# A delta-rule attention block: first taps a head ahead, strengths broadcast by TensorE, decays kept without pair products

**Profiler page.** The page is one execution under the profiler, slowest core; times in us unless marked ns, Lnnn a source line. Parts: engine busy times, 40 slices in busy tenths (PEclk is TensorE's granted clock), DMA queues, the critical chain, the costliest instruction groups (busy, mean ns, idle before and its releaser), DMA issues.

```text
span 745.4 us, 16363 instructions; the slowest of 8 cores (722.9 to 745.4 us)
## 1 busy us (share of the span) xinstructions
PE 632.5 (85%) x6062; PEld 456.0 (61%) x6062; DVE 509.4 (68%) x1299; ACT 318.7 (43%) x983; POOL 417.8 (56%) x490
## 2 busy tenths in 40 slices
PE   3967787737889999999999999999998979799963
PEld 1433343325667777778778677776676656568653
DVE  3487868574447767757757768767777768756394
ACT  1566666542536554454444445444344433221100
POOL 7175848484267467667677677676384836441000
PEclk8999799976899999999999999999999999999996
DMA  8267999989552363263353242242121210070000
GB/s 251 65 171 221 218 224 207 198 207 339 202 179 92 109 200 114 72 199 123 106 197 111 91 157 86 72 157 80 65 87 58 87 57 2 2 310 3 0 1 7
DMA packets 57315, 95.50 MB, mean 128 GB/s; under 512 B 3570, under 2 KB 38259, under 8 KB 54804
## 3 DMA queue, kind: packets, MB, share of 16 engines
q1 hardware_dynamic: 55220, 90.78, 38.1%
q10 hardware_dynamic: 2016, 3.67, 4.1%
HBM read 65.83 MB, written 27.82 MB: 126 GB/s over the span
## 4 chain that ended last, share of the span: by engine, by line
PE 53%; DVE 10%; issue 4%; ACT 3%; POOL 2%; DVEq 0%; POOLq 0%
PE ps L695 18%; PE ps L690 5%; PE ps L680 4%; PE ps L737 4%; PE ps L701 3%; PE ps L758 2%; PE ps L706 2%; PE ps L719 2%; PE ps L743 2%; DVE p_top L1567 2%; DVE p_zw L1573 2%; DVE p_gp L1027 2%; PE ps L884 1%; ACT p_cols L920 1%; PE ps L1417 1%
## 5 line engine op out<-in xcount | busy, mean ns | idle before, releaser
L1190 POOL TENSOR_TENSOR p_wd<-p_wd,p_rows 128x128 f32<-128x128 f32 (+2 forms) x95 | 107.7, 1133 | 69.1 <-DVE p_wd L1027 69.1
L695 PE MATMUL ps<-p_wd,p_gp 128*128 128x128 f32 x672 | 112.3, 288 | 3.4 <-POOL p_wd L1190 3.4
L920 ACT ACTIVATE p_rows<-ps 128x256 f32<-128x256 f32 x128 | 51.5, 403 | 148.5 <-PE ps L680 148.5
L194 PE MATMUL ps<-p_xT,p_w 128*128 128x512 f32 (+1 forms) x256 | 104.7, 566 | 11.1 <-DVE p_y L271 6.2
L1027 DVE TENSOR_TENSOR p_gp<-ps,keep_mn 128x256 f32<-128x256 f32 x224 | 102.0, 491 | 6.8 <-PE ps L690 6.8
L271 DVE SCALAR_TENSOR_TENSOR p_y<-ps,p_cw,p_y 128x511 f32<-128x511 f32 (+2 forms) x144 | 79.1, 605 | 33.8 <-ACT p_y L218 33.5
L695 PEld LDWEIGHTS ps<-p_wd,p_gp 128*128 128x128 f32 x672 | 89.5, 192 | 17.9 <-issue 9.9
L194 PEld LDWEIGHTS ps<-p_xT,p_w 128*128 128x128 f32 x256 | 49.9, 208 | 68.2 <-issue 51.6
L1190 POOL TENSOR_TENSOR p_state<-p_state,p_decay 128x512 f32<-128x512 f32 x60 | 77.1, 1284 | 6.9 <-DMA p_decay<-scratch_ac 6.9
L1027 DVE TENSOR_TENSOR p_u<-ps,p_ru 128x128 f32<-128x128 f32 x128 | 37.2, 291 | 56.1 <-PE ps L695 54.9
L1190 POOL TENSOR_TENSOR p_ru<-p_rows 128x128 f32<-128x128 f32 x128 | 60.8, 476 | 23.1 <-ACT p_kt L920 22.3
(11 more groups left out here) (191 smaller groups left out, 1283.3 us busy)
## 6 DMA issues: line engine op xcount, KB each, us to landing
p_decay<-scratch_ac SPq DMA_DIRECT2D x15, 1024.0 KB, 5.5
p_w<-wpack SPq DMA_DIRECT2D x16, 512.0 KB, 12.1
p_ia<-scratch_ia SPq DMA_DIRECT2D x14, 512.0 KB, 3.7
p_ke<-scratch_ke SPq DMA_DIRECT2D x14, 512.0 KB, 4.6
scratch_ia<-p_ia SPq DMA_DIRECT2D x3, 2048.0 KB, 24.4
scratch_ke<-p_ke SPq DMA_DIRECT2D x3, 2048.0 KB, 19.2
p_strength<-scratch_beta ACTq DMA_DIRECT2D x14, 256.0 KB, 9.3
p_kk<-scratch_kk SPq DMA_DIRECT2D x14, 256.0 KB, 4.9
```

The costliest lines, as they stand in the source:

```text
L194: mm = nc.tensor.matmul(ps[:, u % BANKS, 0:n], w[hg % 2][:, what, k, hh, :], xT[:, k, lo:S], start=(k == 0), stop=(k == KT - 1))
L695: return nc.tensor.matmul(out, lhsT, rhs, start=False, stop=True, skip_group_check=True)
L920: copy = lambda o, i: nc.scalar.activation(o, i, ACT.Copy)
L1190: mul = lambda o, a, b: nc.gpsimd.tensor_tensor(o, a, b, ALU.mult)
```

**Old kernel.**

- time, median of 3 runs: 743.72 us (741.58 to 758.05)
- the profiled execution's own time: 747.26 us
- its span, slowest core: 745.4 us
- spans of the cores: 722.9 to 745.4 us
- busy: TensorE: 632.5 us (85%)
- busy: VectorE: 509.4 us (68%)
- busy: GpSimd: 417.8 us (56%)
- busy: ScalarE: 318.7 us (43%)
- bytes moved by DMA: 95.50 MB

**Reference program.**

```python
q, k, v = (silu(depthwise_conv4(x @ W.T) + b) for W, b in (q, k, v weights))   # k is scaled by 128 ** -0.5
a    = sigmoid(x @ Wa.T + ba)        # decay of each channel and token
beta = sigmoid(x @ Wb.T + bb)        # strength of each head and token
for each token t:                    # state S: 128 x 128 a head
    err = S @ k[t] - v[t]
    S   = a[t][:, None] * S - (beta[t] * err)[:, None] * k[t][None, :]
    o[t] = S @ q[t]
x = layernorm(x + (layernorm(o) * sigmoid(x @ Wg.T)) @ Wo.T)
x = layernorm(x + ternary_feed_forward_with_top_k(x))
```

**Modification.**

- In the first stage there are six `y` tiles, and ScalarE issues the last taps of keys and values of head h+1 ahead of the SiLUs of head h, and the query tap of h+1 ahead of the query SiLU of h.
- The order of the projections in a group puts the heads 0 and 1 ahead of the four decay projections. ScalarE makes the exponentials after all work of the group's first head; VectorE makes the inverse decays in heads 1 and 2 of a group (before: 0 and 1), and GpSimd their products in head 3 (before: 2).
- A head's strengths (one row of `beta`) are spread over 128 partitions by a matmul against a broadcast column of the identity and a ScalarE copy, and no longer by a store to DRAM and one broadcast DMA a head.
- `ia` loses its second slot: the pair products are not stored or zeroed. GpSimd keeps `j01` and `j23` for its own use in the first stage. In the second stage GpSimd makes the two pair products of each leaf anew, straight into `cols` (128 instructions of 128x32), and ScalarE copies 128x64 values there instead of 128x128.

```diff
@@ -75,15 +75,16 @@
...
     nones = sb("nones", [P, P])
-    y = [sb(f"y{i}", [P, S]) for i in range(3)]
+    y = [sb(f"y{i}", [P, S]) for i in range(6)]
     ex = [sb(f"ex{i}", [P, S]) for i in range(HG)]
     pr = [sb(f"pr{i}", [P, S // 2]) for i in two]
+    j01, j23 = sb("j01", [P, STEPS, HG]), sb("j23", [P, STEPS, HG])
     j3, j4 = sb("j3", [P, STEPS, HG]), sb("j4", [P, STEPS, HG])
...
         vr.append(sb(f"vr{i}", [P, STEPS, LEAF, HG]))
-        ia.append(sb(f"ia{i}", [P, STEPS, 2, LEAF, HG]))
+        ia.append(sb(f"ia{i}", [P, STEPS, LEAF, HG]))
         ke.append(sb(f"ke{i}", [P, STEPS, 2, LEAF, HG]))
@@ -92,8 +93,8 @@
...
 
-    ORDER = [(K, 0), (V, 0), (Q, 0), (A, 0), (A, 1), (A, 2), (A, 3), (K, 1), (V, 1), (Q, 1), (K, 2), (V, 2), (Q, 2), (K, 3), (V, 3), (Q, 3)]
...
+    ORDER = [(K, 0), (V, 0), (Q, 0), (K, 1), (V, 1), (Q, 1), (A, 0), (A, 1), (A, 2), (A, 3), (K, 2), (V, 2), (Q, 2), (K, 3), (V, 3), (Q, 3)]
...
@@ -129,11 +130,6 @@
...
         hooks["masks"](sp)
-        sp.wait_ge(sig["beta"], 1)
-        sp.dma_start(scratch["beta"], beta[:, :]).then_inc(sig["beta_out"], 16)
-        sp.wait_ge(sig["beta_out"], 16)
-        for h in two:
-            sp.dma_start(strength[h][:, :], scratch["beta"][h:h + 1, :].broadcast_to([P, S])).then_inc(sig["strength"][h], 16)
 
@@ -148,7 +144,7 @@
...
                 hooks["other_groups"](sp)
-            sp.wait_ge(sig["pair"], 3 * hg + 2)
+            sp.wait_ge(sig["ia"], HG * hg + HG)
             out("ia", ia)
@@ -173,6 +169,14 @@
...
             nc.tensor.matmul(ps[:, GB, 0:S // 2], nones[:, :], pr[h % 2][:, :], start=True, stop=True).then_inc(sig["g_mm"], 1)
+
+        def strength_rows(h):
+
+            if h == 0:
+                pe.wait_ge(sig["beta"], 1)
+            else:
+                pe.wait_ge(sig["strength"], h)
+            nc.tensor.matmul(ps[:, XB, :], ident[0:H, h:h + 1].broadcast_to([H, P]), beta[:, :], start=True, stop=True).then_inc(sig["strength_mm"], 1)
 
@@ -194,11 +198,14 @@
...
                 mm.then_inc(sig["projected"], 1)
+                if what == Q:
+                    strength_rows(h)
                 if what == Q and h >= 2:
...
 
+        pe.wait_ge(sig["strength"], H)
         for _ in range(24):
@@ -213,16 +220,16 @@
...
             act.wait_ge(sig["projected"], unit(what, h) + 1)
-            if n - 2 > 0:
-                act.wait_ge(sig["silu"], n - 2)
-            nc.scalar.activation(y[n % 3][:, 0:m], ps[:, bank(what, h), lo:lo + m], ACT.Identity,
+            if n - 5 > 0:
+                act.wait_ge(sig["silu"], n - 5)
+            nc.scalar.activation(y[n % 6][:, 0:m], ps[:, bank(what, h), lo:lo + m], ACT.Identity,
                                       bias=cw[:, h, at + 4:at + 5], scale=cw[:, h, at + 3:at + 4]).then_inc(sig["y"], 1)
...
             act.wait_ge(sig["conv"], n + 1)
-            src = y[n % 3][:, 0:OUT if what == Q else S]
+            src = y[n % 6][:, 0:OUT if what == Q else S]
             if what == Q:
@@ -233,22 +240,27 @@
...
 
+        for what in (K, V, Q):
+            last_tap(what, 0)
         for h in range(H):
-            for what in (K, V, Q):
-                if h >= 1:
-                    silu(what, h - 1)
-                last_tap(what, h)
-            if h >= 1 and h + 1 < H:
-                act.wait_ge(sig["kt"], h)
-                act.dma_start(strength[(h + 1) % 2][:, :], scratch["beta"][h + 1:h + 2, :].broadcast_to([P, S])).then_inc(sig["strength"][(h + 1) % 2], 16)
+            if h + 1 < H:
+                last_tap(K, h + 1)
+                last_tap(V, h + 1)
+            silu(K, h)
+            silu(V, h)
+            if h + 1 < H:
+                last_tap(Q, h + 1)
+            silu(Q, h)
+            act.wait_ge(sig["strength_mm"], h + 1)
+            if h - 1 > 0:
+                act.wait_ge(sig["kt"], h - 1)
+            nc.scalar.activation(strength[h % 2][:, :], ps[:, XB, :], ACT.Copy).then_inc(sig["strength"], 1)
             if h % HG == 0:
...
                     nc.scalar.activation(ex[n % HG][:, :], ps[:, bank(A, n), :], ACT.Exp, scale=-1.0, bias=nba[:, n:n + 1]).then_inc(sig["a_exp"], 1)
-        for what in (K, V, Q):
-            silu(what, H - 1)
 
...
@@ -287,14 +299,13 @@
...
             if j == 0:
-                dve.wait_ge(sig["zeroed"], 4)
                 if 64 * (hg // 2 - 1) + 64 > 0:
...
                     dve.wait_ge(sig["cio"], hg - 1)
-            nc.vector.tensor_scalar(ia[par][:, :, 0, :, j], ex[h % HG][:, :].rearrange("p (m t) -> p m t", t=LEAF),
+            nc.vector.tensor_scalar(ia[par][:, :, :, j], ex[h % HG][:, :].rearrange("p (m t) -> p m t", t=LEAF),
                                          1.0, IA_MAX, ALU.add, ALU.min).then_inc(sig["ia"], 1)
@@ -320,29 +331,29 @@
...
             tap(Q, h, 1)
-            if hh < 2:
-                inverse_decays(HG * hg + 2 * hh)
+            if hh in (1, 2):
+                inverse_decays(HG * hg + 2 * hh - 2)
             dve.wait_ge(sig["tap"], 6 * h + 6)
             tap(Q, h, 0)
-            if hh < 2:
-                inverse_decays(HG * hg + 2 * hh + 1)
-            if hh == 3 and hg + 1 < GROUPS:
-                leaf_decays(hg)
+            if hh in (1, 2):
+                inverse_decays(HG * hg + 2 * hh - 1)
+            if hh == 0 and hg > 0:
+                leaf_decays(hg - 1)
         partner_keys(H - 2)
+        leaf_decays(GROUPS - 1)
         partner_keys(H - 1)
-        leaf_decays(GROUPS - 1)
 
     def gpsimd(pool):
-        for tile in (ia[0], ke[0], ia[1], ke[1]):
+        for tile in (ke[0], ke[1]):
             nc.gpsimd.memset(tile[:, :, :, :, :], 0.0).then_inc(sig["zeroed"], 1)
...
             pool.wait_ge(sig["silu"], 3 * h + 1)
-            pool.wait_ge(sig["strength"][h % 2], 16 * (h // 2) + 16)
+            pool.wait_ge(sig["strength"], h + 1)
             if hh == 0:
-                pool.wait_ge(sig["zeroed"], 4)
+                pool.wait_ge(sig["zeroed"], 2)
                 if 64 * (hg // 2 - 1) + 64 > 0:
@@ -357,33 +368,32 @@
...
             pool.wait_ge(sig["ia"], 4 * hg + 4)
-            mul(a[:, :, 1, 0], a[:, :, 0, 0], a[:, :, 0, 1]).then_inc(sig["pair"], 1)
-            mul(a[:, :, 1, 2], a[:, :, 0, 2], a[:, :, 0, 3]).then_inc(sig["pair"], 1)
+            if 3 * (hg - 1) + 3 > 0:
+                pool.wait_ge(sig["vr"], 3 * (hg - 1) + 3)
+            mul(j01[:, :, :], a[:, :, 0], a[:, :, 1]).then_inc(sig["pair"], 1)
+            mul(j23[:, :, :], a[:, :, 2], a[:, :, 3]).then_inc(sig["pair"], 1)
             pool.wait_ge(sig["pair"], 3 * hg + 2)
...
                 pool.wait_ge(sig["al"], hg)
-            mul(j4[:, :, :], a[:, :, 1, 0], a[:, :, 1, 2]).then_inc(sig["j4"], 1)
+            mul(j4[:, :, :], j01[:, :, :], j23[:, :, :]).then_inc(sig["j4"], 1)
+            mul(j3[:, :, :], j01[:, :, :], a[:, :, 2]).then_inc(sig["pair"], 1)
 
...
 
-            a = ia[hg % 2]
-            if 3 * (hg - 1) + 3 > 0:
-                pool.wait_ge(sig["vr"], 3 * (hg - 1) + 3)
-            mul(j3[:, :, :], a[:, :, 1, 0], a[:, :, 0, 2]).then_inc(sig["pair"], 1)
-            last = ia[hg % 2][:, STEPS - OUT // LEAF:]
+            a, b = (x[:, STEPS - OUT // LEAF:] for x in (ia[hg % 2], j23))
             out = cio[:, hg]
             nc.gpsimd.memset(out[:, :, 3], 1.0)
-            nc.gpsimd.tensor_scalar(out[:, :, 2], last[:, :, 0, 3], 1.0, None, ALU.mult)
-            nc.gpsimd.tensor_scalar(out[:, :, 1], last[:, :, 1, 2], 1.0, None, ALU.mult)
-            mul(out[:, :, 0], last[:, :, 0, 1], last[:, :, 1, 2]).then_inc(sig["cio"], 1)
+            nc.gpsimd.tensor_scalar(out[:, :, 2], a[:, :, 3], 1.0, None, ALU.mult)
+            nc.gpsimd.tensor_scalar(out[:, :, 1], b, 1.0, None, ALU.mult)
+            mul(out[:, :, 0], a[:, :, 1], b).then_inc(sig["cio"], 1)
 
...
             pool.wait_ge(sig["silu"], 12 * hg + 11)
-            mul(v[:, :, 1], v[:, :, 1], a[:, :, 0, 0]).then_inc(sig["vr"], 1)
-            mul(v[:, :, 2], v[:, :, 2], a[:, :, 1, 0]).then_inc(sig["vr"], 1)
+            mul(v[:, :, 1], v[:, :, 1], a[:, :, 0]).then_inc(sig["vr"], 1)
+            mul(v[:, :, 2], v[:, :, 2], j01[:, :, :]).then_inc(sig["vr"], 1)
             mul(v[:, :, 3], v[:, :, 3], j3[:, :, :]).then_inc(sig["vr"], 1)
@@ -404,11 +414,10 @@
...
                 values(hg - 1)
-            if hh == 1 and hg > 0:
+            if hh == 2 and hg > 0:
                 chunk_decays(hg - 1)
-            if hh == 2:
+            if hh == 3:
                 products(hg)
-            if hh == 3:
                 output_decays(hg)
...
@@ -504,6 +513,7 @@
...
     gc, gx = sb("gc", [P, 2, GROUPS * CHUNK]), sb("gx", [P, HG, 2 * CHUNK])
+    sb("unused", [P, 2 * GROUPS * CHUNK * HG])
     norms["ahead"] = used
...
@@ -572,7 +582,7 @@
...
     def load(sp, c, groups=GROUPS):
-        for tile, name in ((ia[c % 2][:, :, :, :, :].rearrange("p g l r h -> p g (l r h)"), "ia"),
+        for tile, name in ((ia[c % 2][:, :, :, :].rearrange("p g t h -> p g (t h)"), "ia"),
```

(46 more changed lines are left out.)

**After the run.** The edit cost 11.2% of the run time.

The changed kernel takes 825.67 us (median of four runs, 825.45 to 826.04); the kernel before took 748.51 us beside it (median of four, 741.58 to 758.05). The ratio is 1.112, with a 95% interval of 1.109 to 1.115: 83 us slower. The prediction was 730 us.

What follows compares the result with a forecast made beforehand. The prediction took VectorE to set the first stage's pace, itself held up by waits for ScalarE's first taps. It summed 743.7 - 18 (first stage) - 1 (broadcasts, stores, memsets) + 5 (pair products) = 730 us, range 717 to 744.

Steps and rivals of the forecast that it cites:

- The step that failed: First stage: the strength matmul waits for ScalarE's copy of the head before, charged at 2 to 3 us a group.
- VectorE's 30 us of work: First stage, four heads: VectorE's own work of 27.3 us plus an estimated 2.5 us of partner keys.
- The gain that was forecast: First stage: six y tiles ready the taps early; 32.5 us instead of 37.6 a group, 18 us off the path.
- the second step that failed: First stage: VectorE waits 33.5 us for ScalarE's first tap because three y tiles make it wait for the SiLU before.
- 5 us for the pair products: Second stage: 128 small GpSimd products, about 35 us of work, mostly hide behind TensorE; 5 us charged.
- What else was charged: Strength broadcasts, half of the decay stores and the decay tiles' memsets go; nothing waits long for them: 1 us saved.
- The strongest way to a slower kernel: Second stage: GpSimd busy when pair products are due, all 35 us on the path, 760 us; slower by over 2%: 0.07.

**Why the prediction was wrong.**

**The main cause.** The kernel took 825.67 us, 83 us more than before, mainly because the matmul that spreads a head's strengths stands in TensorE's queue ahead of the next head's projections, and waits there for ScalarE's copy of the strengths before it. That copy comes last of all that ScalarE does for a head, and part of that work needs the projections which stand behind the matmul. The loop closes once a head, in 10.6 to 12.2 us at an ordinary head and about 18.8 us at the one that has the four decay projections in it, and four heads take 52.2 us instead of 37.6. With the same matmuls and copies, but each matmul behind the next head's key and value projections, the kernel took 763.88 us; with the strengths brought by DMA as before, 758.35 us. The first stage then ended at 173.9 and 168.8 us instead of 240.2. In the profiles the first stage lost 68 us in this way. Another 22 us went in the second stage, where small GpSimd products stood behind instructions that wait.

The Trainium skill, "TensorE: Matmul & The Clock Gate", section "Architectural detail: the array is 16× 32×32, not 1× 128×128", says that TensorE's queue can pull weight loads ahead of matmuls that are under way, and that the queues of VectorE and ScalarE are strictly first in, first out. In the order of the work the trace agrees: no projection of the next head began while the strength matmul waited, 55.9 us in all, and ScalarE's strength copy came behind the taps and SiLUs ahead of it even while TensorE stood still for it.

**The step that failed.** The prediction saw this wait ("the matmul that spreads a head's strengths waits for ScalarE's copy of the head before, so TensorE falls back to about one head ahead") and priced it from TensorE's side alone: 4.04 us for three projections, about 7 for four decay projections, and from these 2 to 3 us a group beyond VectorE's 30 us of work. It did not follow the copy back through ScalarE's queue. Ahead of each copy stand the key and value taps of the next head, two SiLUs, the query tap of the next head and a query SiLU. A turn of the loop is therefore the sum of TensorE's part (in one turn 1.13 us for strengths, 1.15 for key products, 4.57 for projections) and of what ScalarE does after it (about 3.7 us), one after the other. Over a group it came to 52.2 us, 22 us more than VectorE's 30 us of work, not 2 to 3.

**The gain that was forecast.** The prediction put 18 us on six `y` tiles, as VectorE waited 33.5 us for first taps that a tile held up. This reading of the wait was the second step that failed. In the kernel before, 21.9 of the 33.5 us stood at one head of each group, behind the exponentials of the four decay projections (6.61 us in the longest), 3.2 at the start, and only 8.3 at the ordinary heads. Three tiles had a part at the decay head too, since two SiLUs stood between the exponentials and the taps, but six tiles did not take the wait there away. With six tiles and each strength matmul behind the next projections the waits at ordinary heads fell to 1.0 us, but behind the decay projections VectorE still waited 22.6 us and at the start 5.2, 28.8 in all, and its inverse decays took 2.2 us longer. Behind the first two heads of a group TensorE now makes the decay projections and the next keys and values in one run, while ScalarE stands at the exponentials. Four heads took 37.6 us, as before, and the first stage ended at 173.9 us (168.8 with strengths by DMA) against 171.9. That the decay projections hold up the taps is shown by leaving out one of the two matmuls of each, with the strengths later and the pair products a leaf earlier: against the same kernel with both matmuls VectorE's wait fell from 25.4 to 17.2 us and the stage from 172.8 to 164.5 us. So at most 3 us of the 18 came, and that only with strengths by DMA.

**The second stage.** The prediction charged 5 us for the pair products and feared that all 35 us of their work might come onto the path. Measured: 6.1 us in the first chunk and 15.8 us in the later ones, 22 us. The products took 272 ns on average, 34.7 us in all, so the size of the work was right. What counted was not the work but what it stood behind: with the products ahead of the subtraction that waits for VectorE, the later chunks took 423.4 us instead of 436.6; a leaf earlier still, the first chunk took 22.2 us instead of 29.1. With all 128 products in place the later chunks were then within 1.8 us of before.

**What else was charged.** 1 us for the strength broadcasts, half of the decay stores and two memsets that went: the bytes moved fell from 95.50 to 83.03 MB, but with all the work in place no stretch of any run was more than about 3 us shorter than before. Spreading the strengths by TensorE was no gain even without the loop: with each matmul behind the next projections the kernel took 763.88 us, with the DMAs 758.35. The strongest way to a slower kernel was put on the pair products, at 760 us. The kernel ended at 825.67 us, and three quarters of the loss came in the first stage, where a gain was forecast.

What stays open: with strengths later and pair products earlier the kernel is still 0.7% slower than before (0.3 to 1.1%), which is about 5 us. The strengths' way through TensorE is a candidate, as it cost 5.5 us over the DMAs with the second stage as changed; strengths by DMA together with the earlier pair products was not run, so the cause stays open.

**What to carry to other kernels.**

A semaphore wait put into an in-order queue delays everything behind it. Before adding one, follow its releaser back through that engine's own queue; if anything ahead of the releaser needs something behind the wait, the two engines take turns, and a round lasts as long as the whole turn, not as long as the new work. Moving the waiting instruction behind the work that others need opens the loop; here this took the kernel from 1.112 to 1.023 of before. A second buffer of PSUM might do it too, but was not run. Before a wait is charged to too few buffers, list its single waits with what the releasing engine did ahead of each: here two thirds of the wait stood behind other work, and twice the tiles left it there.

**What the runs showed of the hardware.**

TensorE's clock was lower where it waited more. In the changed kernel from 60 to 240 us the mean granted clock was 0.80; from 60 to 172 us it was 0.86 in the kernel before and 0.84 with the strength matmuls later. A pass of the strength matmul took 800 ns on average in the changed kernel, against 670 with the strength matmuls later, where they did not wait. In the timeline of the changed kernel the two passes of one strength matmul took 2.07 us after a wait of 4.67 us. The granted clock from 32 to 33.6 us was 0.50, the lower of the two levels, 1.2 GHz of 2.4. At a granted clock of 1.00 the two passes took 1.12 us (at 63.52 us).

```profile
...
31.58 2.07 PE L179 MATMUL ps<-p_beta,keep_ident 16*128 16x512 f32 x2 [4.67 <-ACT p_strength L257]
...
```

The inverse decay, one VectorE instruction of 128x512 from SBUF to SBUF, took 1032 ns on average before, 629 in the changed kernel and 1166 with the strength matmuls later. It is short where GpSimd idles and long where GpSimd works, as in the timeline of the kernel with the strength matmuls later and the pair products ahead of the subtraction:

```profile
...
115.08 1.54 POOL L360 TENSOR_TENSOR p_ke<-p_kk,p_strength 128x512 f32<-128x512 f32 x1 [12.80 <-ACT p_strength L258]
...
115.63 1.49 DVE L309 TENSOR_SCALAR p_ia<-p_ex 128x512 f32<-128x512 f32 x1
...
```

GpSimd's product ends at 116.62, and VectorE's instruction, begun at 115.63, ends 0.50 us after it. The Trainium skill, "SBUF — State Buffer", section "Who interferes with whom", says that a VectorE `tensor_scalar` in a two-port mode and a GpSimd instruction exclude each other from a shared pair of ports for a whole instruction. The trace agrees. So a part of VectorE's shorter busy time in the changed kernel (500.6 us against 509.4) was only the slack that the loop gave GpSimd: 16 instructions at 403 ns less are 6.4 us of the 8.8.
